# One maximum operation for two heads, and three single score banks, in the full attentions of a sixteen-stage network

**Trace summary.** How to read it: one execution, slowest core, us unless ns; L and a number is a source line. 1 busy time by engine, 2 the same in 40 slices (tenths; PEclk the granted TensorE clock), 3 DMA queues, 4 the chain that set the end, 5 groups by cost and what they waited for, 6 DMA issues and landing times. The chain is left out here.

```text
span 9562.3 us, 113873 instructions
## 1 busy us (share of the span) xinstructions
PE 7864.0 (82%) x40464; PEld 3426.0 (36%) x40468; DVE 5837.8 (61%) x9578; ACT 4560.5 (48%) x5752; POOL 433.1 (5%) x629
## 2 busy tenths in 40 slices
PE   5556888898788889769795968788887888897999
PEld 3442222344322234346442433322233333342344
DVE  5654888443588844449753545699965555453455
ACT  6773777434377743443233333277742444433232
POOL 0000000000000000001000000000000111100000
PEclk7776999999799999879997989899998676898999
DMA  0001000000100000012100000200001000000000
GB/s 10 1 1 42 16 16 11 18 0 2 42 18 15 11 18 1 2 35 69 42 7 8 2 3 9 42 15 18 11 8 42 14 16 13 15 1 1 0 15 9
DMA packets 168948, 148.30 MB, mean 16 GB/s; under 512 B 97392, under 2 KB 132528, under 8 KB 167152
## 3 DMA queue, kind: packets, MB, share of 16 engines
q1 hardware_dynamic: 168432, 141.48, 5.0%
HBM read 112.30 MB, written 27.53 MB: 15 GB/s over the span
## 5 line engine op out<-in xcount | busy, mean ns | idle before, releaser
L1234 DVE TENSOR_REDUCE a_halves<-a_ring 128x1 f32<-128x512 f32 (+3 forms) x3840 | 2315.7, 657 | 494.2 <-PE a_ring L1075 354.7
L1218 ACT ACTIVATE a_prob<-a_s_ps 128x1024 f32<-128x1024 f32 (+3 forms) x1920 | 1810.5, 980 | 986.8 <-PE a_s_ps L1112 981.2
L1075 PE MATMUL a_ring<-a_ks,a_qs 51*128 51x512 bf16 (+3 forms) x3840 | 1002.1, 397 | 370.2 <-DVE a_halves L1234 235.7
L510 ACT ACTIVATE m_gated<-m_gate_ps,m_ba 128x512 f32<-128x512 f32 x896 | 615.2, 687 | 1331.2 <-PE m_gate_ps L427 1244.7
L457 PE MATMUL m_out_ps<-m_hid,m_wd 128*128 128x512 f32 x2048 | 1052.5, 596 | 3.1 <-DVE m_hid L659 3.1
L1128 PE MATMUL a_o_ps<-a_prob,v 128*9 128x512 f32 (+3 forms) x7680 | 1036.6, 614 | 7.2 <-ACT a_prob L1218 3.5
L1112 PE MATMUL a_s_ps<-a_qs,a_ks 51*128 51x512 bf16 (+3 forms) x3840 | 757.0, 392 | 135.1 <-ACT a_qs L1196 71.4
L659 DVE TENSOR_TENSOR m_hid<-m_gated,m_weight_ps 128x512 f32<-128x512 f32 x512 | 352.0, 688 | 560.8 <-PE m_out_ps L457 361.3
L1112 PEld LDWEIGHTS a_s_ps<-a_qs,a_ks 51*128 51x128 bf16 x3840 | 186.6, 94 | 1088.7 <-ACT a_prob L1218 638.3
L650 DVE SCALAR_TENSOR_TENSOR m_hid<-m_up_ps,m_bb,m_gated 128x512 f32<-128x512 f32 x384 | 288.3, 751 | 465.5 <-PE m_out_ps L457 459.9
L457 PEld LDWEIGHTS m_out_ps<-m_hid,m_wd 128*128 128x128 f32 x2048 | 385.3, 190 | 477.2 <-issue 448.2
(11 more groups left out here) (482 smaller groups left out, 10399.6 us busy)
## 6 DMA issues: line engine op xcount, KB each, us to landing
s_cn<-c_rows SPq DMA_DIRECT2D x64, 512.0 KB, 3.6
heads<-i_part SPq DMA_DIRECT2D x192, 128.0 KB, 1.7
a_qs<-heads SPq DMA_DIRECT2D x768, 32.0 KB
a_ks<-heads SPq DMA_DIRECT2D x768, 32.0 KB
m_wa<-in_L_ffn_W SPq DMA_DIRECT2D x2, 2048.0 KB
m_wd<-in_L_ffn_W SPq DMA_DIRECT2D x2, 2048.0 KB
x<-in_L_attn_a_x SPq DMA_DIRECT2D x1, 2048.0 KB, 7.9
a_qs<-a_zero_bf SPq DMA_DIRECT2D x128, 12.0 KB
```

The costliest lines, as they stand in the source:

```text
L510: nc.scalar.activation(gated[0:rows, u % 2, :], gate_ps[0:rows, u % 2, :], ACT.Silu if glu else ACT.Relu, bias=bias).then_inc(s.gated, 1)
L1075: mm = nc.tensor.matmul(ring[:, (use + i) % 3, 0:keys], qs[rows, g, pair, q * 128:(q + 1) * 128], ks[rows, g, pair, kh * TB:kh * TB + keys ...
L1218: nc.scalar.activation(prob[:, step % 4, 2 * pair:2 * pair + 2, off:TB], s_ps[:, use % 2, :, off:TB], ACT.Exp, scale=SCALE).then_inc(s.s_r ...
L1234: V.reduce_max(halves[:, q // 4, j * 4 + q % 4, kh:kh + 1], ring[:, use % 3, 0:keys], AX.X).then_inc(s.ring_read, 1)
```

**Starting point.**

- median of 3 runs: 9564.24 us (9559.31 to 9566.58)
- the profiled execution: 9564.04 us, span 9562.3 us
- busy TensorE (PE) / VectorE (DVE) / ScalarE (ACT): 7864.0 / 5837.8 / 4560.5 us
- L1234, reduce of the maxima, all four attentions: 3840 operations, 2315.7 us
- L1218, exponentials, all four attentions: 1920 operations, 1810.5 us
- 1300 to 1400 us, inside the first full attention: DVE busy 89.13 us, PE 89.54 us, ACT 73.17 us, granted clock 1.00

**Computes.**

```python
qkv = h @ w_qkv + b_qkv
q, k, v = jnp.split(qkv, 3, axis=-1)        # each B x S x 16 heads x 8
scores = jnp.einsum('bqhd,bkhd->bhqk', q, k) / np.sqrt(DK)
attn = jax.nn.softmax(scores, axis=-1)
o = jnp.einsum('bhqk,bkhd->bqhd', attn, v).reshape(B, S, D)
x = x + o @ w_o + b_o
```

**Modification.** The full attentions get a function of their own; the causal one keeps the old function. In the new one the tiles are laid out otherwise in PSUM: `ring` has two buffers of two banks, and the two heads of a pair are reduced by one VectorE operation (128x2 out of 128x1024); `s_ps` has three single banks, each holds one head's scores, and ScalarE takes 32 exponentials of 512 per step. The scores of a unit wait until the bank of the unit's second head is free. `turn` writes one bank, with the four heads at partitions 0, 32, 64 and 96, and `rows` is four copies of 3x512 in place of two of 3x1024. The order of the work on TensorE is the same. Below is the core of the new function, with unchanged parts left out.

```diff
+def full_attention(nc, name, scratch, v_all, target, w):
...
+        s_ps = ps("s_ps", [128, 3, TB])
+        ring = ps("ring", [128, 2, 2, TB])
...
+        STEPS = 2 * GROUPS
+        KT = SEQ // 128
+        LEAD = 8
+        TURN_AT, COPY_AT = 2 * KT - 4, 2
+        TAIL = (4, 7, 10)
+        units = [(kt, pair) for kt in range(KT) for pair in range(2)]
+        group_maxima = [(pair, q, kh) for half in range(2) for pair in range(2) for q in range(4 * half, 4 * half + 4)
+                        for kh in range(2)]
+        NM, M0 = len(group_maxima), len(group_maxima) // 2
+        def issued(it, n):
+            return min(M0 + LEAD + it * M0 + n, GROUPS * NM)
+        def first_step(it):
+            return it * KT
+        def score_use(it, n, r):
+            return 2 * (it * len(units) + n) + r + it + 1 + (n > TURN_AT and it + 1 < STEPS)
+        def turn_use(it):
+            return score_use(it - 1, TURN_AT, 1) + 1 if it else 0
...
+        def bank_free(pe, use):
+            if use >= 2:
+                if kinds[use - 2] == "sums":
+                    pe.wait_ge(s.inv_ready, number[use - 2])
+                elif kinds[use - 2] == "spread":
+                    pe.wait_ge(s.on_ready, number[use - 2])
+                else:
+                    pe.wait_ge(s.ring_read, number[use - 2])
...
+            def maximum(m, use):
+                G, k = divmod(m, NM)
+                g = G % 4
+                pair, q, kh = group_maxima[k]
+                if k == 0:
+                    pe.wait_ge(stacks[g], (G // 4 + 1) * STACKS)
+                bank_free(pe, use)
+                for r in range(2):
+                    rows = slice(64 * r, 64 * r + ROWS)
+                    mm = nc.tensor.matmul(ring[:, use % 2, r, :], qs[rows, g, pair, q * 128:(q + 1) * 128],
+                                          ks[rows, g, pair, kh * TB:(kh + 1) * TB], start=True, stop=True,
+                                          skip_group_check=True)
+                mm.then_inc(s.ring, 1)
+            def turn(it):
+                use = turn_use(it)
+                pe.wait_ge(s.chain, 5 * (it + 1))
+                if use >= 3:
+                    pe.wait_ge(s.s_read, use - 2)
+                for j in range(4):
+                    for q in range(4):
+                        mm = nc.tensor.matmul(s_ps[32 * j:32 * j + PARTS, use % 3, q * 128:(q + 1) * 128],
+                                              nparts[:, it % 2, j * 4 + q, :], ident_bf[:], start=True, stop=True)
+                mm.then_inc(s.sc, 1)
+            def scores(it, n):
+                G, half = divmod(it, 2)
+                g = G % 4
+                kt, pair = units[n]
+                if n == 0:
+                    pe.wait_ge(s.rows, it + 1)
+                    pe.wait_ge(s.s_read, turn_use(it) + 1)
+                if score_use(it, n, 1) >= 3:
+                    pe.wait_ge(s.s_read, score_use(it, n, 1) - 2)
+                for r in range(2):
+                    rows = slice(64 * r, 64 * r + ROWS)
+                    mm = nc.tensor.matmul(s_ps[:, score_use(it, n, r) % 3, :], ks[rows, g, pair, kt * 128:(kt + 1) * 128],
+                                          qs[rows, g, pair, half * TB:(half + 1) * TB], start=True, stop=True,
+                                          skip_group_check=True)
+                    mm.then_inc(s.sc, 1)
...
+            def rows(it):
+                G, half = divmod(it, 2)
+                use = turn_use(it)
+                act.wait_ge(s.sc, use + 1)
+                for j in range(4):
+                    r, pair = divmod(j, 2)
+                    copy = nc.scalar.activation(qs[64 * r + MAXR:64 * r + MAXR + PARTS, G % 4, pair, half * TB:(half + 1) * TB],
+                                                s_ps[32 * j:32 * j + PARTS, use % 3, :], ACT.Copy)
+                    if j >= 2:
+                        copy.then_inc(s.rows if j == 2 else s.s_read, 1)
+            def copy_output(it):
+                act.wait_ge(s.pv, first_step(it + 1))
+                if it % 2:
+                    act.sem_inc(s.stack_used, 1)
+                if it:
+                    act.wait_ge(s.on_ready, it)
+                nc.scalar.activation(o_sb[:], o_ps[:], ACT.Copy).then_inc(s.o_copied, 1)
+            act.wait_ge(s.consts, CONSTS)
+            rows(0)
+            for it in range(STEPS):
+                for n, (kt, pair) in enumerate(units):
+                    if n == COPY_AT and it:
+                        copy_output(it - 1)
+                    step = first_step(it) + kt
+                    if pair == 0 and step >= 4:
+                        act.wait_ge(s.pv, step - 3)
+                    for r in range(2):
+                        use = score_use(it, n, r)
+                        act.wait_ge(s.sc, use + 1)
+                        nc.scalar.activation(prob[:, step % 4, 2 * pair + r, :], s_ps[:, use % 3, :], ACT.Exp,
+                                             scale=SCALE).then_inc(s.s_read, 1)
+                    if n == TURN_AT and it + 1 < STEPS:
+                        rows(it + 1)
+            copy_output(STEPS - 1)
...
+            def maximum(m, use):
+                G, k = divmod(m, NM)
+                pair, q, kh = group_maxima[k]
+                dve.wait_ge(s.ring, use + 1)
+                both = halves[:, q // 4, :, kh].rearrange("p (r t) -> p r t", r=2)
+                V.reduce_max(both[:, :, 4 * pair + q % 4], ring[:, use % 2, :, :], AX.X).then_inc(s.ring_read, 1)
...
@@ stages 1, 3 (and in the same way stage 10)
-                    attention(nc, f"a{n}", scratch, v_all, xn, q)
+                    full_attention(nc, f"a{n}", scratch, v_all, xn, q)
```

More of the change, by code:

```diff
@@ L1292, in _ @@
                     if it and n in tail(half):
+                        use = issued(it, n + 1) + tails(it, n)
+                        if kinds[use] == "sums":
+                            invert(it - 1, use)
+                        elif kinds[use] == "spread":
+                            weigh(it - 1, use)
+                        else:
+                            add_output(it - 1, use)
+            end = GROUPS * NM + 3 * (STEPS - 1)
+            invert(STEPS - 1, end)
+            weigh(STEPS - 1, end + 1)
@@ new lines, in _, with sb, ps, tails @@
+            add_output(STEPS - 1, end + 2)
+    release(nc, s)
+def full_attention(nc, name, scratch, v_all, target, w):
+    inter = w["interleaved"]
+    GROUPS = BATCH * HEADS // 4
+    SCALE = float(DH) ** -0.5
+    ROWS, MAXR = 51, 32
+    with ExitStack() as ctx:
+        def sb(n, shape, dt=F32):
+            return ctx.enter_context(nc.sbuf_tensor(f"{name}_{n}", shape, dt))
+        def ps(n, shape):
+            return ctx.enter_context(nc.psum_tensor(f"{name}_{n}", shape, F32))
+        s_ps = ps("s_ps", [128, 3, TB])
+        ring = ps("ring", [128, 2, 2, TB])
+        o_ps = ps("o_ps", [128, TB])
+        qs = sb("qs", [128, 4, 2, SEQ], BF16)
+        ks = sb("ks", [128, 4, 2, SEQ], BF16)
+        prob = sb("prob", [128, 4, 4, TB])
+        halves = sb("halves", [128, 2, 16, 2])
+        nmax = sb("nmax", [128, 16])
+        nrest = sb("nrest", [128, 16])
+        nparts = sb("nparts", [128, 2, 16, PARTS], BF16)
+        wo = sb("wo", [128, 4, 128])
+        bo = sb("bo", [128, 1])
+        total = sb("total", [128, 4])
+        ident = sb("ident", [128, 128])
+        ident_bf = sb("ident_bf", [128, 128], BF16)
+        zero_bf = sb("zero_bf", [128, TB], BF16)
+        o_sb = sb("o_sb", [128, TB])
+        inv = sb("inv", [128, 16])
+        inv_rows = sb("inv_rows", [128, TB])
+        on = sb("on", [128, TB])
+        s = semaphores(nc, name, "loads zeroed consts ones stacks0 stacks1 stacks2 stacks3 stack_used ring ring_read "
+                                 "chain sc s_read rows pv o_copied inv_ready inv_rows_ready on_ready")
+        stacks = (s.stacks0, s.stacks1, s.stacks2, s.stacks3)
+        bias = w.get("bo") is not None
+        LOADS = 16 * (16 + bias)
+        STACKS = 16 * 26
+        STEPS = 2 * GROUPS
[15 more added lines that the diff above has]
+            return score_use(it - 1, TURN_AT, 1) + 1 if it else 0
+        def tails(it, n):
+            return 3 * (it - 1) + sum(u < n for u in TAIL) if it else 0
+        kinds = ["max"] * issued(0, 0)
+        for it in range(STEPS):
+            for n in range(len(units)):
+                kinds += ["max"] * (issued(it, n + 1) - issued(it, n))
+                if it and n in TAIL:
+                    kinds.append(("sums", "spread", "project")[TAIL.index(n)])
+        kinds += ["sums", "spread", "project"]
+        counts, number = collections.Counter(), []
+        for kind in kinds:
+            what = "max" if kind == "project" else kind
+            counts[what] += 1
+            number.append(counts[what])
+        def bank_free(pe, use):
[4 more added lines that the diff above has]
+                    pe.wait_ge(s.on_ready, number[use - 2])
+                else:
```

(200 more changed lines are left out.)

**After the run.** The kernel now needs 2.8% more time.

The changed kernel takes 9832.69 us (median of 4 runs, 9815.75 to 9856.31) against 9564.92 us before: 2.83% slower, ratio 1.0283 with a 95% interval of 1.026 to 1.0305. The prediction said slower, but 9630 us, in a range that ends at 9720.

The account below looks back on a forecast made before the run. VectorE was nearest to the bound, 81% busy with reduces, but a ScalarE chain would swallow its gain and keep ordinary key tiles level. Once-a-step costs, 0.7 us net over 96 steps, add 67 us: 9630 us, range 9500 to 9720.

Parts of the forecast that it names:

- VectorE's gain: Full attentions: two reduces of 683 ns become one of 1.2 us, so a key tile could take about 2.4 us, not 2.68.
- a chain through ScalarE: Ordinary key tile: scores to exponential's end 1.13 us, then 0.53 and 1.04 us on TensorE; 2.65 to 2.7 us, staying level.
- 0.1 us for a semaphore: Key tile, between first exponential and next unit's scores: about 0.1 us, counted within the 1.13 us from scores through exponential.
- 0.7 us a step: Net loss per step in the full attentions, after adding the once-a-step costs and setting some slack against them.
- terms for the turn: Once a step: four row copies of 0.58 us replace two of 1.015, and scores wait for a 0.6 us exponential; about 0.7 us.
- a further 0.5: Once a step: output copy up to 0.4 us, and sums and project waiting for whole double reduces 0.1 us.
- a slack: Some slack, given no size, set against the added costs of a step to reach 0.7 us net.
- the copy of the output: Once a step: the 0.6 us copy now stands straight in the chain, costing up to 0.4 us.
- The prediction's other way out: Scores overlap better with exponentials, VectorE's bound rules, each step 1 us shorter, about 9470 us; chance of faster 0.24.
- the last step: End of the sum: 0.7 us a step net, times 96 steps in three attentions, gives 67 us.

**Why the prediction went the right way and fell short by 200 us.**

**What was right.** The prediction said that VectorE's gain would be swallowed by a chain through ScalarE: with one score bank per head and three in all, a unit's scores can start only once the first exponential of the unit before is done. The trace has it so. An ordinary key tile takes 2.65 us from values to values (1079.79 to 1082.44 us) where it took 2.68; TensorE stands idle 0.53 us before the scores, for an exponential. The prediction's 0.1 us for a semaphore came from no row; here 0.05 us pass between the exponential (from 1081.25 us, 0.60 long) and the scores that waited for it (1081.90). Two double reduces run in 2.36 us where four single ones ran in 2.48, so VectorE's work on a tile shrinks by 0.12 us only; its wait for the maxima's matmuls rose from 50.9 to 105.4 us in 500.

**The size of the waits** was forecast at 0.7 us a step. An undisturbed step, one at the full clock throughout, takes 25.63 us (values at 1079.79 to values at 1105.42) where it took 24.95: 0.68. The agreement is in part luck. The prediction's own terms for the turn (row copies of 0.58 in place of 1.015 us, and an exponential of 0.6) add up to 0.9 and not to the 0.7 it wrote, and it then set a further 0.5 against a slack that it did not size. Against the trace its parts were off and cancelled. The two tiles around the turn, where ScalarE copies the maxima's rows four times and the scores wait for an exponential after them, take 3.14 + 4.18 us in place of 3.02 + 3.25, 1.05 more and not 0.7; the copy of the output costs 0.11 and not up to 0.4; and the tile that holds the spread is 0.32 us shorter, which was not forecast.

**How these waits divide** can be read from steps at the full clock. Such a step takes 24.95 us in the kernel before; 25.41 with four single score banks, four row copies, split exponentials and single reduces; 26.14 with one of the score banks less; and 25.63 in the changed kernel, which has double reduces in addition. So copies and split exponentials cost 0.46 us a step, the missing score bank 0.73, and the double reduces give back 0.51. VectorE's gain is real, but the bank that it takes costs more. The prediction's other way out, a step 1 us shorter by VectorE's bound, did not come about.

**What failed** is the last step, where 0.7 us a step times 96 steps was taken for the whole loss, 67 us. It took for granted that TensorE's own durations stay those of the kernel before, and so had no term for the clock. They do not stay. Once a step TensorE now stands idle for 1.46 us behind the row copies, where it was 0.50. After 18 of the 19 such waits between 1100 and 1600 us the granted clock falls from 1.00 to 0.50, for about 3 or about 7 us, and the values' matmuls take up to 1.90 us in place of 1.05, the scores 0.61 in place of 0.39. This lies on the chain that sets the time there. From 1100 to 1600 us the mean granted clock is 0.92 and the step 27.3 us.

**The main cause, with its number.** The lowered TensorE clock is three quarters of the loss. With five matmuls of zeros put into that idle time, and all of the change and its waits for ScalarE left in place, the kernel took 9634.4 us (9630.09 to 9640.0), the granted clock in the first full attention was 1.00 from 1100 to 1600 us, and its steps took 25.63 to 25.71 us. Of the 265 us between the changed kernel and the one before (9568.15 beside this run), 198 are the lowered clock and 66 are the waits, 0.69 us a step. In the other direction, the kernel before with 1.0 us more of idle time at the same place, and nothing else of the change, took 9783.05 us, 215 more: some 96 us for the operation, if it costs its own length, and 119 for the clock.

**The double reduce and the clock.** With the single reduces put back and the three score banks left as changed, the kernel took 9827.15 us, near the 9832.69 of the full change. This does not mean that the double reduces do nothing. The step at the full clock is 0.5 us longer there, but the granted clock is 0.95 in place of 0.92 from 1100 to 1600 us, with slow values after 11 of 18 such waits in place of 18 of 19, and the two differences happen to cancel. Why the clock falls less often there is open.

The Trainium skill, in TensorE: Matmul & The Clock Gate, "What's actually happening", puts it that "the default state is throttled, and activity releases the throttle". This case's trace agrees in its direction: added matmuls that compute nothing took the granted clock from 0.92 to 1.00 and the time down by 198 us.

**What stays open.** Not each gap of 1.46 us brings the clock down: the one that ends at 1078.12 us did not. Which do was not settled. The changed kernel's runs spread over 40 us and those of the filled one over 10, but with the single reduces put back, where the clock falls too, they spread over 2, so the falling clock alone does not explain the spread. A fourth score bank beside the single reduces gave 9717.57 us, with 1.30 us of idle time left behind the row copies and a granted clock of 0.95; how the 0.46 us a step that remain there at the full clock divide between the row copies and the split exponentials was not tested.

**What to carry to other kernels.**

Where TensorE's chain sets the time, a longer wait is not priced by its own length alone: look at the granted clock before and after the longest idle time of each step, and where it has grown, as here from 0.50 to 1.46 us, allow for the matmuls that follow at half speed. When banks are moved from one use to another, follow the buffer that loses one: there the next use can no longer start while the last is still being read. Here that cost 0.73 us a step, more than the 0.51 that the merged reduces gained. If such an idle time can't be removed, a few matmuls that add zeros may be cheaper than the clock; here they gave back three quarters of the loss.

**What was not expected of the hardware.**

- The granted clock fell to half behind idle times of 1.30 us (four score banks), 1.46 (the changed kernel) and 1.52 (the old one with the added copy), each once in a step of 25 to 27 us. From 1100 to 1600 us slow values followed 14 of 19, 18 of 19 and 19 of 19 of them. With 0.50 us in the same place, in the kernel before, the clock stayed at 1.00 there. In all four kernels a second wait of 0.44 to 0.53 us follows; its part was not tested.
- Matmuls whose operands are all zeros held the granted clock at 1.00: five of them a step took it there from 0.92.
- A VectorE maximum over two times 512 elements out of two banks takes 1223 ns against 683 for 512, but back to back two of them take 2.36 us and four small ones 2.48: merging saves 0.06 us a pair, not the 0.14 that the single durations suggest.
